# Half of U's moves on VectorE in the beats without solve work and without returned rows

## The edit

In a beat that has a half-tile, no solve work and no returned rows to add, ScalarE moves the first two of the four sequences' rows of U and VectorE the other two. By the plan of beats these are beats 67 to 78, halves 48 to 59. VectorE's part counts on a semaphore of its own, and who needs UX waits for both. In all other beats ScalarE moves all four, as before.

```diff
+def shares(j):
+
+    _, h, lo, _, hi = PLAN[j]
+    return h is not None and lo == hi and j not in FINISH
...
+        ux_dve = sem("ux_dve")
...
+        shared_u = []
+        for j_, (_, h_, _, _, _) in enumerate(PLAN):
+            if h_ is not None:
+                shared_u.append((shared_u[-1] if shared_u else 0) + shares(j_))
+
+        def wait_ux(eng, h):
+
+            eng.wait_ge(ux_made, h + 1)
+            if shared_u[h]:
+                eng.wait_ge(ux_dve, shared_u[h])
...
-            def u_out(h):
+            def u_out(h, batches):
...
-                for b in range(B):
+                for b in range(batches):
...
-                    u_out(h)
+                    u_out(h, B // 2 if shares(j) else B)
...
+            def u_half(h):
+
+                dve.wait_ge(u_ps, h + 1)
+                if h >= 2:
+                    dve.wait_ge(r_ps, h - 1)
+                for b in range(B // 2, B):
+                    rows = slice(b * TS, (b + 1) * TS)
+                    ins = v.tensor_copy(UX[h % 2][rows, b, :], psU[h // 2 % 2][rows, :])
+                ins.then_inc(ux_dve, 1)
+
             def norm_a(i):
                 u, q = i // 4 % 2, i % 4
-                dve.wait_ge(ux_made, 2 * i + 2)
+                wait_ux(dve, 2 * i + 1)
...
                 solve(lo, mid)
+                if shares(j):
+                    u_half(h)
                 norm_before(at)
...
             def update(h):
...
-                pe.wait_ge(ux_made, h + 1)
+                wait_ux(pe, h)
```

## The computation

```python
xn = layernorm(x)
x = x + attn(xn) + ffn(xn)

# attn: 16 heads of 8 features; k = rmsnorm(xn per head), q = k, v = -(xn @ W.T)
#   per token t:  S = lam * S
#                 err = v_t - k_t^T S
#                 S = S + beta * k_t (x) err
#                 o_t = q_t^T S
#   attn = layernorm(static_out + o) * w + b
# ffn: a shared expert, and the best two of 8 experts per token:
#   square(relu(x @ fc.T)) @ pj.T, width 512
```

## Baseline

| | before |
|---|---|
| time, median of 3 | 452.5 us (451.53 to 454.46) |
| the profiled execution's own time | 453.87 us |
| its span | 452.1 us |
| TensorE matmul, busy | 378.2 us (84%) |
| VectorE, busy | 354.2 us (78%) |
| ScalarE, busy | 315.8 us (70%) |
| moves of U on ScalarE (L782), 256 of them | 65.4 us, 255 ns each |
| mean granted TensorE clock | 0.973 |

### Its profile

One profiled execution on the slowest core, in us unless ns is written; L12 is line 12 of the kernel. 1 busy time (PEld: TensorE's weight loads), 2 busy tenths in 40 slices (PEclk: granted clock), 3 DMA queues, 4 the chain that ended last, 5 costly groups with the idle time before them and its releaser, 6 DMA issues.

```text
span 452.1 us, 10040 instructions
## 1 busy us (share of the span) xinstructions
PE 378.2 (84%) x3172; PEld 284.0 (63%) x3172; DVE 354.2 (78%) x731; ACT 315.8 (70%) x842; POOL 186.6 (41%) x200
## 2 busy tenths in 40 slices
PE   0479989998999889998888899988898888787980
PEld 0347877786988566665556666656666566565770
DVE  5869884698899978899779889979888972333796
ACT  2777856363768478778667878767788778878660
POOL 5075000050648665555555654545656453220000
PEclk9999989998999899999999999999999999999895
DMA  8510020061334333233322332332333243109315
GB/s 226 165 47 1 1 70 2 0 217 35 100 100 129 94 95 106 84 98 101 95 77 80 102 106 81 102 102 77 100 99 99 85 115 93 42 21 289 95 42 133
DMA packets 37826, 41.89 MB, mean 93 GB/s; under 512 B 5168, under 2 KB 26032, under 8 KB 37648
## 3 DMA queue, kind: packets, MB, share of 16 engines
q1 hardware_dynamic: 28752, 29.83, 22.7%
q0 software_dynamic: 4544, 9.32, 7.1%
q10 hardware_dynamic: 4480, 2.10, 1.8%
HBM read 32.38 MB, written 8.85 MB: 91 GB/s over the span
## 4 chain that ended last, share of the span: by engine, by line
PE 49%; DVE 23%; ACT 16%; issue 9%; DMA 1%; ACTq 0%; DVEq 0%
PE ps L1334 14%; PE ps L1432 8%; PE ps L1370 6%; ACT xn L782 5%; DVE tmp L1131 4%; PE ps L1357 4%; DVE xs L1230 4%; PE ps L1420 4%; DVE tmp L1150 4%; PE ps L1489 3%; PE ps L1475 2%; ACT sh L690 2%; DVE xn L1049 2%; PE ps L1320 2%; DVE R L1172 2%
## 5 line engine op out<-in xcount | busy, mean ns | idle before, releaser
L606 POOL DMA_INDIRECT slot_y<-slot_sb,dest_of x71 | 84.8, 1194 | 122.9 <-ACT slot_sb L845 118.2
L684 ACT ACTIVATE sh<-ps 128x512 f32<-128x512 f32 x103 | 61.4, 596 | 84.7 <-PE ps L1334 84.6
L600 POOL DMA_INDIRECT slot_sb<-table,row_of x71 | 78.2, 1102 | 71.3 <-DVE row_of L1104 47.6
L1334 PE MATMUL ps<-slot_sb,wst 128*128 128x128 f32 x568 | 80.0, 285 | 8.8 <-issue 4.4
L1172 DVE TENSOR_TENSOR R<-ps,same 128x512 f32<-128x512 f32 x64 | 43.9, 687 | 53.7 <-PE ps L1489 53.6
L1334 PEld LDWEIGHTS ps<-slot_sb,wst 128*128 128x128 f32 x568 | 70.2, 193 | 19.5 <-issue 14.0
L1131 DVE TENSOR_TENSOR tmp<-ps,GY 128x1024 f32<-128x1024 f32 (+3 forms) x88 | 74.8, 876 | 8.9 <-PE ps L1432 8.2
L1370 PE MATMUL ps<-pj_sb,sh 128*128 x568 | 76.6, 279 | 0.0
L1370 PEld LDWEIGHTS ps<-pj_sb,sh 128*128 128x128 f32 x568 | 72.6, 199 | 0.6 <-issue 0.6
L782 ACT COPY xn<-ps 32x128 f32<-32x128 f32 x256 | 65.4, 255 | 4.8 <-PE ps L1475 2.6
L1150 DVE SCALAR_TENSOR_TENSOR tmp<-tmp,powr 128x1792 f32<-128x1792 f32 (+13 forms) x56 | 67.9, 1213 | 0.3
(11 more groups left out here) (170 smaller groups left out, 474.9 us busy)
## 6 DMA issues: line engine op xcount, KB each, us to landing
wst<-fcT SPq DMA_DIRECT2D x71, 256.0 KB
table<-xn SPq DMA_DIRECT2D x4, 512.0 KB, 3.2
pj_sb<-pjT SPq DMA_DIRECT2D x1, 2048.0 KB, 8.9
KT<-slot_y SPq DMA_DIRECT2D x8, 256.0 KB, 4.5
tmp<-slot_y SPq DMA_DIRECT2D x8, 256.0 KB, 5.2
slot_sb<-table,row_of POOLq DMA_INDIRECT x71, 3.2
slot_y<-slot_sb,dest_of POOLq DMA_INDIRECT x71, 2.3
xs<-x SPq DMA_DIRECT2D x8, 128.0 KB, 4.4
```

The source lines that it names most:

```text
L600: g.indirect_dma_start(out=xg[t % XG], out_offset=None, in_=table, in_offset=bass.IndirectOffsetOnAxis(ap=row_of[:, t:t + 1], axis=0)).the ...
L606: g.indirect_dma_start(out=slot_y, out_offset=bass.IndirectOffsetOnAxis(ap=dest_of[:, t:t + 1], axis=0), in_=ys[t % NY], in_offset=None).t ...
L684: a.activation(hr[n % 2], psH[n % 2], ACT.Relu).then_inc(h_relu, 1)
L1334: ins = mm(psH[n % 2][:, f * P:f * P + P], w[:, f * P:f * P + P], of, start=True, stop=True)
```

## A guess before measuring

The prediction took ScalarE's moves of U to bound the last twelve half-tile beats. Shrinking or vanishing waits gave 3.8 + 1.1 = 4.9 us, less a few tenths for an extra TensorE wait: 447.8 us, range 446.2 to 450.0 us.

## Measured

The edit saved 1.5% of the run time.

| | before | after |
|---|---|---|
| time, median | 453.48 us (451.53 to 454.85, 4 runs) | 446.76 us (445.46 to 447.45, 4 runs) |
| ratio | | 0.985, 95% interval 0.980 to 0.990 |
| the profiled execution's own time | 453.87 us | 446.66 us |
| its span | 452.1 us | 444.9 us |
| ScalarE busy in the twelve beats | 38.2 us | 32.1 us |

What follows compares the result with a forecast made beforehand.

Steps and rivals of the forecast that it cites:

- The path: Last twelve half-tile beats: ScalarE's four moves release the update, 0.44 us after the down-projection; afterwards the update waits for the down-projection.
- VectorE's moves: In each beat, VectorE's two moves need at most 0.56 us, ending near 393.9, before ScalarE's second at 394.22.
- The sum: Over the twelve beats, TensorE's 11 waits for moves, 7.0 us, shrink or vanish: 3.8 + 1.1 = 4.9 us gained.
- nine waits in ordinary beats: TensorE's nine waits for the moves not behind a norm on ScalarE, 3.8 us together, vanish.
- the two beats with the norm's passes: TensorE's waits of 1.52 and 1.7 us behind a norm on ScalarE each shrink by the full 0.53 us.
- TensorE's extra wait: One wait more on TensorE in each of the twelve beats, costing a few tenths of a us in all.
- The low clock: TensorE's low clock in six more beats would add 7.8 us, giving 455.6 us; slower by over 1%: chance 0.04.
- That it arrives at the end: From 423 us on, the chain runs through VectorE's additions without a transfer, so the twelve beats' gain reaches the end.

## Review

### Why the forecast had the direction and was short of the gain

**The main cause of the outcome: in each of the twelve beats the update of the state is released earlier, because its last move of U ends two moves sooner.** The chain update, up-projection, relu, decay, moves, update set the beat. With two of the four moves on VectorE, the ordinary beats of the shared expert went from 3.40 to 3.47 us down to 2.89 to 2.95 us, and the twelve beats from 46.82 to 39.80 us. The kernel went from 453.48 to 446.76 us. With one move on VectorE instead of two the kernel took 450.5 us. With all four it took 449.48 us: VectorE's fourth move ends later, and the ten ordinary beats (those in which ScalarE does not run the norm's passes) grew from 31.16 to 34.75 us, although ScalarE was busy 6.5 us less over the twelve. With two and two, and ScalarE's load put back by moves that no other engine waits for, the ten ordinary beats kept four fifths of their gain, in a kernel of 449.73 us.

The two beats in which ScalarE also runs the norm's four passes are another case. There all of ScalarE's work ahead of the moves delays them, and its load is what counts: they lasted 5.06 and 5.67 us before, 4.48 and 4.16 us with the change, 3.70 and 3.33 us with three moves on VectorE, and 5.13 and 5.85 us with the load put back; 5.67 and 5.85 us hold a stretch of low clock. They hold 2.09 of the 7.02 us, of which 0.96 us is the clock (below).

**The path.** The forecast said that ScalarE's moves release the update and that behind the change the down-projection would. Right: the update had waited 0.44 us for the moves in an ordinary beat, and afterwards the chain of these beats holds TensorE's pieces alone. The update starts 1.09 us behind the start of the down-projection in every ordinary beat from the sixth on, and the chain has 1.09 us for the eight matmuls of an up-projection too, which is TensorE's own pace. The moves left on ScalarE end only 0.07 us ahead of the update in these beats, so the two bounds lie 0.02 us apart by the 0.05 us that a release took before. With three moves on VectorE the ten ordinary beats got no shorter (31.97 us against 31.16 us); its third move then ends 0.10 us ahead of the update and may be what holds it, so that run shows that a further move gains nothing, and not which engine binds with two and two.

**VectorE's moves.** The forecast bounded two by 0.56 us from an operation on four times the rows, ending before ScalarE's. They took 0.60 us and ended at 391.36 us against ScalarE's 391.64 us. The bound was 0.04 us short, since a move of 32 rows took 293 ns, no less than the 284 ns of the operation on 128 rows; it did not matter. The Trainium skill, "VectorE: DVE Perf Modes", section "The TRN2 errata", gives (120 + FD) cycles at 0.96 GHz for PSUM to SBUF on VectorE and (172 + FD) at 1.2 GHz on ScalarE, without a faster mode, where FD is the elements of a row. For 128 that makes an estimated 258 and 250 ns. The trace has a mean of 293 ns for VectorE and 255 ns for ScalarE, so it agrees on ScalarE within 5 ns, and on VectorE it is 35 ns above the estimate and decides.

**The sum, mis-sized in three terms.** The forecast was 4.9 us in the trace: 3.8 us for nine waits in ordinary beats, and 0.53 us in each of the two beats with the norm's passes. The beats gave 7.02 us.

- The nine ordinary beats: 4.62 us (32.61 to 27.99 us) against 3.8 us. The wait in brackets is too small a measure of what the update can gain. In six of the nine the update started 0.44 us behind the profile's end of the down-projection and now starts 0.07 us ahead of it (391.71 against 390.62 + 1.16), as the profile only models the ends of matmuls: 0.51 us a beat. In the other three the wait was 0.38 us and the gain 0.45 us. That makes 4.4 of the 4.62 us; the rest lies behind the update.
- The first of the twelve beats, which the forecast left out since no wait was shown there: 0.31 us (3.48 to 3.17 us).
- The two beats with the norm's passes: 0.58 and 1.51 us against 0.53 us each. Of the 1.51 us, 0.96 us is the low clock of the kernel before: a second profile of that kernel has this beat at 4.71 us without it. That leaves 0.55 us for the moves, so here the 0.53 us was right and the clock's part had been put at nothing.

A few tenths for TensorE's extra wait were taken off; no run shows such a cost.

**The low clock.** TensorE at 1.2 GHz (granted clock 0.50) was the forecast's strongest way to end slower, at 455.6 us, should it come more often. It went the other way, 0.8 to 1.0 us in the changed kernel's favour, about a seventh of the gain; the forecast had priced one stretch at 1.3 us. Whole executions bear the share out. Four of the kernel before with a mean granted clock of 0.979 took 452.57 to 453.51 us, and three of the changed kernel with 0.978 to 0.980 took 446.66 to 447.45 us: at the same clock 5.9 of the 6.7 us remain. Both profiles of the kernel before have one stretch of it in these beats, behind a TensorE wait of 1.69 us in one and 1.52 us in the other; the changed kernel has none, with waits of 0.94 and 1.13 us. The other long wait in each profile of the kernel before (1.52 us in the first, 1.70 us in the second) had none behind it. With the load put back there was one behind a wait of 1.77 us, and none behind one of 1.58 us. With the last beat's four moves left on ScalarE there was none behind a wait of 1.67 us, and that kernel took 447.08 us. All three stretches lay behind waits of over 1.5 us, but four such waits had none, so that long waits bring them is argued, not shown. The Trainium skill, "TensorE: Matmul & The Clock Gate", Part 1, has the gate pass either half or all of the clock's pulses. The windows agree: those that lie wholly inside or outside a stretch show 0.50 or 1.00.

**That it arrives at the end.** Right: from the first addition of returned rows to the end it took 28.5 us before and after.

**The number.** 447.8 us was forecast and 446.76 us measured; the gain was put at 4.7 us and was 6.7 us, for the three terms above. That the number came within 1.0 us is in part luck: it started from 452.5 us, the median of three executions, and the kernel before has 453.48 us here and 453.66 and 453.69 us in the two later groups. From 453.48 us the same gain gives 448.8 us. The forecast gave "within 1%" a little more chance than "faster by over 1%"; it became 1.5%.

### What to carry to other kernels

Where two engines pass work back and forth once a beat, find the cycle in the chain and count the pieces on it: taking 0.53 us out of it is worth 0.53 us a beat until the next bound, here TensorE's own matmuls, which left 0.51 us of it. Measure the next bound from start to start of the instruction that is released, not from the idle time in brackets, which a modelled end of a matmul cuts by 0.07 us. And split such work so that both shares end together: in the ordinary beats two and two (31.16 us for the ten) beat every other split, with one move on VectorE (33.33 us), three (31.97 us) or all four (34.75 us). The beats in which ScalarE has a long job of its own (4.48 and 4.16 us) were better with three on VectorE (3.70 and 3.33 us). The kernel with three took 445.36 us, and its executions (444.38 to 446.10 us) overlap with those of two and two (445.46 to 447.45 us). A split chosen by the kind of beat was not run.

### What the runs showed of the hardware

- A move of 32 rows by 128 float32 from PSUM to SBUF took VectorE 293 ns, and another operation of VectorE, a multiplication read from PSUM on 128 rows by 128, took 284 ns: a quarter of the rows did not make the move shorter. ScalarE took 255 ns for the same move.
- VectorE and ScalarE read different rows of the same PSUM tile at the same time (391.12 to 391.36 us), and ScalarE's two moves took 0.52 us there, no longer than half of the 1.06 us that its four took alone.
- The low-clock stretch changed place between two executions of the same kernel, 417 to 421 us in one and about 388 to 392 us in the other, at about the same cost: an up-projection of 1.92 and 1.96 us instead of 1.06 to 1.16 us.
